# Step tables of a three-layer interaction network laid out anew, and the last tile's sum tree placed ahead of its last quad

### Which function is being tuned?

```python
# x: (512, 39, 16); w0: (39*39, 128); w1, w2: (39*128, 128)
x0 = x; xk = x
for idx, s in enumerate([128, 128, 128]):
    w = weights[idx].reshape(39, fk, s)      # fk = 39, then 128, 128
    out = einsum('bid,bjd,ijs->bsd', x0, xk, w) + biases[idx][None, :, None]
    outs.append(out)
    xk = out
return sum(concatenate(outs[1:], axis=1), axis=-1)
```

### Which lines change?

The tables of steps and engines get new numbers. One quad of tile 0 and one of tile 3 more go to VectorE, one of tile 4 fewer. Eight of the ten rests of w1 are made by VectorE (six before), and all ten roundings by ScalarE (eight before), at steps that tables name. GpSimd makes 3, 4 and 5 chunks of the pairs of groups 1, 2 and 3 (0, 6 and 7 before) and the rest of group 1's last chunk of pairs. In the last tile VectorE adds the eight lanes to two ahead of its last quad, which it then adds into these two lanes. The last product with the blocks is cut in two, in two banks; VectorE copies the first part and ScalarE the second, and the bias product of the second half of y2 stands ahead of it.

```diff
 SPLIT = [
-    "SVSSVSVSVS",
+    "SVSSVSVVVS",
     "SVVSSVSSVS",
+    "SVSSVVSSSV",
+    "SSVSSVSVVV",
+    "SSVSSSSSVV",
+    "SVSSSSVVVS",
     "SVSSSVVSSV",
-    "SVSSSVSVVS",
-    "SSVVSVSSSV",
-    "SVSSSSVSVV",
-    "SVSSSVVSVS",
-    "SVSVSSVSVV",
+    "SVSSSVVSVV",
 ]
+MERGED = len(VQ[NT - 1]) - 1
-G_LAST = [(0, F // 4), (F // 4, GC)]
+G_LAST = [(0, F // 3), (F // 3, GC)]
 PAIRS_STEP = [
     [],
-    [2, 4, 5, 6, 7, 9, 10],
-    [12, 15, 17, 18, 20, 22, 23],
-    [31, 32, 37, 38, 40, 43, 44],
+    [1, 3, 4, 5, 7, 9, 10],
+    [8, 16, 19, 22, 25, 26, 27],
+    [31, 32, 33, 34, 37, 41, 45],
 ]
 LAYER0_STEP = [
     [],
-    [6, 8, 9, 10, 11, 13, 17],
-    [23, 25, 27, 30, 31, 34, 35],
-    [42, 43, 45, 50, 51, 52, 54],
+    [8, 9, 10, 14, 15, 17, 18],
+    [22, 24, 28, 29, 32, 33, 34],
+    [43, 45, 50, 52, 53, 54, 56],
 ]
-LAST_STEP = [0, 11, 27, 50]
-H0_STEP = [0, 15, 33, 53]
-FOLD_STEP = [19, 26, 33, 42, 52, 64, 71]
-INTO_G_STEP = [25, 32, 39, 50, 62, 69, 76]
-LAST_POOL = []
+LAST_STEP = [0, 7, 29, 49]
+H0_STEP = [0, 15, 35, 55]
+FOLD_STEP = [21, 27, 35, 45, 51, 65, 73]
+INTO_G_STEP = [27, 32, 38, 49, 63, 73, 78]
+LAST_POOL = [1]
 PAIRS_POOL = [
     [],
-    [],
-    [0, 1, 2, 3, 4, 6],
-    [0, 1, 2, 3, 4, 5, 6],
+    [0, 2, 3],
+    [0, 2, 4, 6],
+    [0, 1, 4, 5, 6],
 ]
-W1_POOL = [1, 4, 5, 6]
-W1_ROUND_VECTOR = [2, 3]
-W1_AHEAD = 3
+W1_POOL = [4, 5]
+W1_ROUND_VECTOR = []
+W1_ROUND_STEP = [-1, -1, -1, -1, 0, 3, 5, 6, 6, 7]
+W1_SPLIT_STEP = [-1, -1, 1, 1, 1, 3, 5, 11, 11, 14]
...
+        bankl = [bankg, banks[0]]
...
             for n in range(2):
+                if n:
+                    act.wait_ge(s_g, NT + 1)
+                    nc.scalar.activation(*last_g_home(1), ACT.Copy).then_inc(s_gs, 1)
                 act.wait_ge(s_y, n + 1)
...
+            def merge(t, n):
+                lanes = slots[t % 2]
+                dve.wait_ge(s_q, Q_AT[t, NSUM[t]] + 1)
+                dve.wait_ge(s_v, V_DONE[t, VQ[t][n]])
+                done = 2 * TREE.index(t)
+                nc.vector.tensor_tensor(lanes[:, ACC:SUM, :], lanes[:, ACC:SUM, :], lanes[:, SUM:SLOTS, :],
+                                        ALU.add).then_inc(s_fp, 1)
+                dve.wait_ge(s_fp, done + 1)
+                nc.vector.tensor_tensor(lanes[:, 0:2, :], lanes[:, 0:2, :], lanes[:, 2:4, :], ALU.add).then_inc(s_fp, 1)
...
+                    merged = t == NT - 1 and n >= MERGED
+                    if t == NT - 1 and n == MERGED:
+                        merge(t, n - 1)
                     for m in range(WIDE[k]):
                         i = FIELD[k] + m
-                        part = slots[t % 2][:, ACC + m, :]
+                        part = slots[t % 2][:, ACC + (m % 2 if merged else m), :]
...
-            for lo, hi in G_LAST:
-                nc.vector.tensor_copy(gs[:, lo:hi, BC - BT:BC], g_bank(NT - 1)[:, lo:hi, :]).then_inc(s_gl, 1)
+            nc.vector.tensor_copy(*last_g_home(0)).then_inc(s_gl, 1)
...
+            def last_into_g():
+                pe.wait_ge(s_f, NT)
+                pe.wait_ge(s_gs, NT - 1)
+                for n, (lo, hi) in enumerate(G_LAST):
+                    nc.tensor.matmul(last_g(n), h1[:, :], xblk[:, NT - 1, BT * lo:BT * hi],
+                                     start=True, stop=True).then_inc(s_g, 1)
...
             pe.wait_ge(s_gs, HT)
+            y2_bias(0)
             y2_half(0)
-            into_g(NT - 1)
-            pe.wait_ge(s_gs, NT - 1)
+            pe.wait_ge(s_v, QI * (len(V_AT) - RING + 1))
+            y2_bias(1)
+            last_into_g()
             y2_half(1)
```

More of the change, by code:

```diff
@@ L263, in build @@
         s_gs = sem("g_copied")
-        s_gl = sem("last_g_parts_copied")
+        s_gl = sem("last_g_first_part_copied")
         s_y = sem("y2_half_ready")
@@ L329, in g_bank, with last_g, last_g_home @@
             return bankg[:, 0:BT * GC].rearrange("p (i b) -> p i b", i=GC)
+        def last_g(n):
+            lo, hi = G_LAST[n]
+            return bankl[n][:, 0:BT * (hi - lo)]
+        def last_g_home(n):
+            lo, hi = G_LAST[n]
+            return gs[:, lo:hi, BC - BT:BC], last_g(n).rearrange("p (i b) -> p i b", b=BT)
         def sub(eng, out, a, b):
@@ L415, in _ @@
                 sp.dma_start(w2s[:, pair_columns(j)], run(w2, pair_columns(j))).then_inc(s_w2, 16)
-            sp.wait_ge(s_gs, NT - 1)
-            sp.wait_ge(s_gl, len(G_LAST))
+            sp.wait_ge(s_gs, NT)
             sp.dma_start(y1, gs[:, F, :]).then_inc(s_out, 16)
@@ L473, in _ @@
             round_h0(0, 1)
-            round_w1(1)
-            round_w1(2)
-            round_w1(3)
+            for k in range(1, NQ):
+                if W1_ROUND_STEP[k] < 0:
+                    round_w1(k)
             act.wait_ge(s_w0p, len(W0SUMS) - 1)
@@ L501, in _ @@
                     a.then_inc(s_s, 1)
-                if t == 0 and k + 4 < NQ:
-                    round_w1(k + 4)
+                for q in range(NQ):
+                    if W1_ROUND_STEP[q] == u:
+                        round_w1(q)
                 if u in LAST_ROUND_AT:
@@ L534, in split_w1 @@
                     sub(nc.vector, wl[:, columns(k)], wf[:, columns(k)], wh[:, columns(k)]).then_inc(s_wv, 1)
+            def merge(t, n):
[7 more added lines that the diff above has]
+                nc.vector.tensor_tensor(lanes[:, 0:2, :], lanes[:, 0:2, :], lanes[:, 2:4, :], ALU.add).then_inc(s_fp, 1)
             def fold(t):
                 lanes = slots[t % 2]
-                dve.wait_ge(s_q, Q_AT[t, NSUM[t]] + 1)
-                dve.wait_ge(s_v, V_DONE[t, VQ[t][-1]])
[L542 to L548, removed]
+                if t in TREE:
+                    if t < NT - 1:
+                        merge(t, len(VQ[t]) - 1)
+                    dve.wait_ge(s_fp, 2 * TREE.index(t) + 2)
+                else:
+                    dve.wait_ge(s_q, Q_AT[t, NSUM[t]] + 1)
+                dve.wait_ge(s_v, V_DONE[t, VQ[t][-1]])
                 if t:
@@ L581, in _ @@
             split_h0(0, 0)
-            split_w1(1)
+            for k in range(1, NQ):
+                if W1_SPLIT_STEP[k] < 0 and k not in W1_ROUND_VECTOR:
+                    split_w1(k)
             split_h0(0, 1)
@@ L590, in _ @@
             for u, (t, k) in enumerate(STEPS):
-                if t == 0 and k + 2 < NQ:
-                    split_w1(k + 2)
+                for q in range(NQ):
+                    if W1_SPLIT_STEP[q] == u:
+                        split_w1(q)
                 if u in FOLD_AT:
@@ L605, in _ @@
                             dve.wait_ge(s_f, t - 1)
+                    merged = t == NT - 1 and n >= MERGED
+                    if t == NT - 1 and n == MERGED:
+                        merge(t, n - 1)
                     for m in range(WIDE[k]):
                         i = FIELD[k] + m
-                        part = slots[t % 2][:, ACC + m, :]
+                        part = slots[t % 2][:, ACC + (m % 2 if merged else m), :]
                         seed = prod[:, P_AT[t, 0] % PRODS, m * S:(m + 1) * S] if m < SHORT else b1t[:, :]
-                        if n:
+                        if merged and m < 2 and n == MERGED:
+                            dve.wait_ge(s_fp, 2 * len(TREE))
+                        elif merged:
+                            dve.wait_ge(s_v, V_DONE[t, k] - QI + m - 1)
+                        elif n:
                             dve.wait_ge(s_v, V_DONE[t, VQ[t][n - 1]] - QI + m + 1)
@@ L645, in _ @@
                 sum_w0(nc.gpsimd, pool.wait_ge, n).then_inc(s_w0p, 1)
-            for k in range(W1_AHEAD):
-                split_w1(k)
+            for k in range(NQ):
+                if W1_SPLIT_STEP[k] < 0:
+                    split_w1(k)
             pool.wait_ge(s_w0r, 1)
@@ L651, in _ @@
             for u, (t, k) in enumerate(STEPS):
-                if t == 0 and k + W1_AHEAD < NQ:
-                    split_w1(k + W1_AHEAD)
+                for q in range(NQ):
+                    if W1_SPLIT_STEP[q] == u:
+                        split_w1(q)
                 n = SQ[t].index(k) if k in SQ[t] else 0
@@ L717, in into_g, with y2_bias @@
                 nc.tensor.matmul(bankg[:, 0:BT * GC], h1[:, :], xblk[:, t, :], start=True, stop=True).then_inc(s_g, 1)
+            def last_into_g():
[4 more added lines that the diff above has]
+                                     start=True, stop=True).then_inc(s_g, 1)
+            def y2_bias(n):
+                nc.tensor.matmul(banky[n][0:HB, 0:S], times_d[:, 0:HB], b2r[:, :], start=True, stop=False)
             def y2_half(n):
-                nc.tensor.matmul(banky[n][0:HB, 0:S], times_d[:, 0:HB], b2r[:, :], start=True, stop=False)
                 for i in range(F):
-                    for m, (first, _) in enumerate(G_LAST):
-                        if n and i == first:
-                            pe.wait_ge(s_gl, m + 1)
+                    if n and i == G_LAST[0][0]:
+                        pe.wait_ge(s_gl, 1)
+                    if n and i == G_LAST[1][0]:
```

(1 more changed line is left out.)

### What did one profiled run look like?

How to read it: one execution, slowest core, us unless ns; L and a number is a source line. 1 busy time by engine, 2 the same in 40 slices (tenths; PEclk the granted TensorE clock), 3 DMA queues, 4 the chain that set the end, 5 groups by cost and what they waited for, 6 DMA issues and landing times.

```text
span 93.5 us, 1732 instructions; the slowest of 8 cores (91.9 to 93.5 us)
## 1 busy us (share of the span) xinstructions
PE 84.6 (91%) x506; PEld 65.6 (70%) x506; DVE 71.8 (77%) x187; ACT 61.8 (66%) x212; POOL 59.9 (64%) x59
## 2 busy tenths in 40 slices
PE   6989869499997999799999999999999999999860
PEld 2279648287864688488788888878887888867550
DVE  0148598699999943999999719999799963999532
ACT  2611551999719699658569937969987999960120
POOL 6007080894974999998964999990884795383000
PEclk9999999999888999999999999999999999999999
DMA  3899999999956999970000000000000000000010
GB/s 35 278 211 314 304 292 319 327 362 340 312 196 206 231 254 334 314 249 23 4 0 0 7 0 0 0 0 0 7 0 0 0 0 0 7 0 0 0 28 7
DMA packets 4829, 11.59 MB, mean 124 GB/s; under 512 B 827, under 2 KB 1444, under 8 KB 4820
## 3 DMA queue, kind: packets, MB, share of 16 engines
q1 hardware_dynamic: 4532, 10.96, 38.8%
q10 hardware_dynamic: 288, 0.52, 1.8%
HBM read 11.42 MB, written 0.07 MB: 123 GB/s over the span
## 4 chain that ended last, share of the span: by engine, by line
PE 41%; DVE 15%; ACT 11%; DMA 10%; POOL 7%; issue 6%; SPq 5%; POOLq 0%; DVEq 0%
DMA wf<-in_w 10%; ACT prod L499 7%; DVE slots L613 6%; POOL slots L668 6%; PE banks L678 5%; PE banks L681 5%; PE banks L677 5%; PE bankh L702 5%; PE bankv L677 5%; PE bankv L681 4%; PE bankv L678 4%; PE bankg L717 4%; ACT wh L457 3%; PE bankv L727 3%; DVE wl L333 3%
## 5 line engine op out<-in xcount | busy, mean ns | idle before, releaser
L499 ACT ACTIVATE prod<-banks,xc 128x128 f32<-128x128 f32 x180 | 49.8, 402 | 8.5 <-PE banks L681 7.9
L668 POOL TENSOR_TENSOR slots<-slots,prod 128x512 f32<-128x512 f32 x23 | 30.5, 1331 | 5.0 <-ACT prod L499 3.2
L613 DVE SCALAR_TENSOR_TENSOR slots<-bankv,xc,slots 128x128 f32<-128x128 f32 x100 | 27.1, 339 | 0.4 <-PE bankv L681 0.4
L677 PE MATMUL banks<-wh,h0h 128*128 128x512 f32 (+1 forms) x47 | 21.5, 458 | 0.7 <-ACT h0h L442 0.3
L681 PE MATMUL banks<-wh,h0l 128*128 128x512 f32 (+1 forms) x47 | 18.2, 388 | 0.0
L678 PE MATMUL banks<-wl,h0h 128*128 128x512 f32 (+1 forms) x47 | 18.1, 386 | 0.0
L664 POOL TENSOR_TENSOR slots<-prod 128x512 f32<-128x512 f32 x8 | 10.5, 1310 | 8.8 <-ACT prod L499 8.8
L555 DVE TENSOR_REDUCE h<-slots 128x128 f32<-128x1024 f32 x6 | 12.0, 1999 | 5.3 <-POOL slots L668 5.3
L677 PE MATMUL bankv<-wh,h0h 128*128 128x512 f32 x33 | 14.8, 449 | 1.4 <-POOL wl L333 0.8
L702 PE MATMUL bankh<-z,w0s 128*128 128x256 f32 (+2 forms) x50 | 14.1, 365 | 1.5 <-DVE z L367 1.4
L681 PE MATMUL bankv<-wh,h0l 128*128 128x512 f32 x33 | 13.0, 395 | 0.0
(11 more groups left out here) (64 smaller groups left out, 87.5 us busy)
## 6 DMA issues: line engine op xcount, KB each, us to landing
wf<-in_w SPq DMA_DIRECT2D x4, 512.0 KB, 10.3
w2s<-in_w SPq DMA_DIRECT2D x4, 512.0 KB, 10.4
x<-in_xz SPq DMA_DIRECT2D x3, 512.0 KB, 10.4
xblk<-in_xblocks SPq DMA_DIRECT2D x4, 320.0 KB, 13.5
x<-in_xz SPq DMA_DIRECT2D x3, 384.0 KB, 11.3
x<-in_xz SPq DMA_DIRECT2D x3, 256.0 KB, 12.1
prod<-in_w0pq ACTq DMA_DIRECT2D x2, 256.0 KB, 4.7
w2s<-in_w SPq DMA_DIRECT2D x1, 448.0 KB, 7.6
```

The source lines that it names most:

```text
L499: a = nc.scalar.activation(to[:, lane], banks[S_AT[t, k] % RING][:, lane], ACT.Copy, scale=xc[:, t, i:i + 1])
L613: nc.vector.scalar_tensor_tensor(out=part, in0=bankv[v % RING][:, m * S:(m + 1) * S], scalar=xc[:, t, i:i + 1], in1=part if n else seed, o ...
L668: nc.gpsimd.tensor_tensor(sums, sums, second, ALU.add).then_inc(s_q, 1)
L677: nc.tensor.matmul(o, ah, bh, start=start, stop=False)
```

### How long did it take before?

| | |
|---|---|
| time, median of 3 runs | 95.65 us (95.52 to 101.71) |
| the profiled execution, time | 95.27 us |
| its span on the slowest core | 93.5 us |
| TensorE busy | 84.6 us (91%) |
| VectorE busy | 71.8 us (77%) |
| ScalarE busy | 61.8 us (66%) |
| GpSimd busy | 59.9 us (64%) |
| rest of a quad of w1 on GpSimd, mean | 1318 ns |
| product of a lane on VectorE / on ScalarE, mean | 339 / 402 ns |
| sum of four lanes on GpSimd, mean | 1331 ns |

### What was expected?

TensorE's waits before about 39 us, with VectorE full, and the kernel's end were taken as the limits. Terms 0.6 + 0.3 + 0.4 = 1.3 us, taken as 1.1, gave 94.5 us, range 93.1 to 95.9 us.

### Faster or slower?

The kernel now needs 1.2% less time.

The changed kernel took 94.18, 94.36 and 94.52 us, the kernel before 95.43, 95.52 and 95.65 us beside it: 0.9876 of the time, with a 95% interval of 0.9843 to 0.991. Two further executions, 102.01 and 102.28 us, had two cores held at a mean granted clock of 0.83 and are left out, as the 101.71 us of before is. Measured again on another chip, over more executions, the ratio was 0.9946 (0.9907 to 0.9985): 94.47 against 95.05 us. The gain is 1.2 us by the first and 0.5 to 0.6 us by the second measurement, so between a half and one and a quarter per cent.

What follows compares the result with a forecast made beforehand.

Steps and rivals of the forecast that it cites:

- likeliest case: Whole kernel: a time within 2% of the kernel before, chance 0.69, against 0.26 for faster and 0.05 for slower.
- three terms: Gains summed: 0.6 us from rests of w1, 0.3 from the earlier tree, 0.4 from cutting the last product and copies.
- The rests: Stretch from 20 to 30 us: about half of TensorE's 1.4 us waiting for rests of w1 returns, 0.5 to 0.7 us.
- The clock: Stretch from 20 to 30 us: up to 1.4 us more if the granted clock kept its upper level.
- The end: After layer 1's last product: earlier tree 0.3 us, product and copies cut in two with earlier bias row 0.4 us.
- the tree ahead of the last quad: Last tile: summing eight lanes to two before VectorE's last quad gains 0.1 to 0.6 us, 0.3 in the sum.
- The product and the copies cut in two: Kernel end: two banks, two engines and an earlier bias row start the second half of y2 about 0.4 us sooner.
- The way to a slower kernel: First tiles: more work on full VectorE delays them over 2 us, about 97.8 us; slower by over 2% had chance 0.05.

### Why was the prediction right, and where its steps were not?

The main cause of the outcome is the new step tables, and not the new end: with the tables alone and the end of before the kernel took 94.08 us, the changed kernel 94.47 us and the kernel before 95.05 us on the same chip. The tables gain only with the new treatment of w1 among them: with w1 rounded and split as before and everything else new, the kernel took 1.0084 of the time before (1.0047 to 1.0121). The new treatment of w1 without the other tables was not run. The gain is small because one VectorE subtraction, the rest of w1's last quad (quad 9), lands beside a row of GpSimd sums: TensorE waits 1.6 to 1.8 us for it on seven of eight cores, and on the one core without that wait layer 1 ended 1.79 us or more ahead of all others.

- **The time.** Forecast were 94.5 us and a gain of 1.1 us; measured were 94.2 to 94.5 us and ratios of 0.9876 and, again, 0.9946. The range and the likeliest case held. That the sum came out right is in part luck: of its three terms one had the wrong sign and one was twice too large, and a gain of 0.45 us that it did not hold made up for them.
- **The rests, 0.5 to 0.7 us.** The forecast was that about half of 1.4 us of waiting for rests comes back. Only 0.6 us of that wait lay in the stretch from 20 to 30 us that the prediction looked at; the 0.8 us ended at 13.16 us. The last product of layer 1 started 0.75 us sooner on the slowest core (82.47 against 83.22 us), near the size forecast, but not by that way. Both waits went, and one of 1.7 us came, so the waits for these rests alone would have made it 0.3 us later. From its first to its last product layer 1 took 69.50 us on the slowest core in place of 72.25; no run shares this out between the tables and the clock. The picture of VectorE as merely full missed the wait that came: the rest of quad 9 took 3.55 us beside GpSimd and 1.32 us on one core of eight. Where it was short, the core's last product came at 79.73 us. Moved two steps earlier it took 4.55 to 4.57 us on all eight cores and the kernel 1.0316 of before; put behind the rests of quads 7 and 8 it was quick on seven cores, and on the eighth three such subtractions took 6.79 us and made the kernel 98.5 us. By the Trainium skill, page "SBUF — State Buffer", section "SBUF: two separate sides", a VectorE instruction with two SBUF inputs and a GpSimd one that reads SBUF contend for a shared pair of ports under an exclusive lock: whichever starts first has it for its whole instruction, and the other blocks. The traces agree that VectorE is blocked, but the stay is longer than one GpSimd instruction (3.55 and 4.57 us against 1.3 us).
- **The clock, up to 1.4 us kept apart from the sum.** In the profile before, all eight cores had a granted clock of 0.81 or 0.82 from 25 to 30 us, and a 512-column product took 0.43 us there against 0.39 us; the profile after has 1.00. But on the chip of the second measurement the kernel before had means of 0.98 to 1.00, took 95.05 in place of 95.52 us, and the gain shrank to 0.5 to 0.6 us. On a third chip it took 95.46 us at such clocks, so the chips differ by as much. The clock may have been part of the first gain; how much was not settled, as only one profile of the kernel before shows its windows.
- **The end, 0.7 us.** This is the step that failed. The prediction let the tree ahead of the last quad bring 0.1 to 0.6 us, though it had seen that the tree then needs GpSimd's last sum. Measured, it costs 0.55 us: from the last product of layer 1 to the second half of y2 it is 4.68 us with it and 4.13 us with the tree alone put back behind the quad. The prediction named the wait and said that the last quad follows the tree, but it did not add them up: a tree that starts at 84.4 to 84.7 us, 1.1 us of tree, 1.06 us for the four products of the last quad (a quarter of the 4.22 us that 16 took) and 0.29 us of fold end at 86.85 to 87.15 us, and the kernel before had its folded tile at 86.81 us. By its own rows the step could gain nothing. What stands behind a wait on one engine is delayed too: VectorE idled 0.76 us, nearly all of it with the quad's products ready, work it could have done in that time. The product and the copies cut in two, with the bias row computed earlier, were forecast at 0.4 us and brought 0.20 us (4.33 against 4.13 us): the second half of y2 starts 0.30 us sooner behind the product with the blocks, but the bias product ahead of it makes that product start 0.10 us later.
- **What the sum left out.** The tables alone shorten the end from 4.78 to 4.33 us, 0.45 us that no term of the prediction held. By the timelines it is the new place of the fold of tile 6 that frees VectorE ahead of the end: the kernel before stood there 2.26 us for GpSimd with a finished quad behind, and the new one does not wait; that place alone was not tried. The 0.45 and 0.20 us less the 0.55 us are the 0.10 us by which the whole end got shorter.
- **The way to a slower kernel, 97.8 us,** by a VectorE that delays the first tiles, did not come, but it was near: one number of a step table changed, quad 9's rest two steps earlier, made the kernel 3% slower through that engine.

### What carries over to other kernels?

Ahead of a wait, put the work whose operands are there: a reduction moved forward "off the path" is lost when its last input comes late and it blocks what stands behind it in the same queue. Place a VectorE instruction with two SBUF operands where GpSimd has no row of work, and look at its duration on every core; the time of an eight-core kernel is that of the core that draws the worst case. When a sum of terms comes out right, measure the terms one by one before you trust them.

### What did the runs show of the hardware?

- A subtraction of 128x512 on VectorE takes 0.69 us alone, and 1.3, 3.55 or 4.57 us beside back-to-back GpSimd sums of 1.3 us. It passed over several ends of GpSimd instructions: with quad 9's rest two steps earlier it began at 24.61 us and ended at 29.18 us, and a product and three sums of GpSimd had ended in between. Why it gets in at one such end and not at another is open.
- The same program had both cases in one execution: 1.32 us on one core and 3.54 to 3.67 us on seven; in a variant 2.43 us on core 0 and 6.79 us on core 3. When it began does not decide it alone: in two executions of the changed kernel it was short (1.10 to 1.41 us) where it began 0.43, 0.52 and 0.74 us after the start of a GpSimd sum, and long (3.53 to 3.67 us) at 0.63 and at 0.73 to 0.76 us. No run isolated what does.
- The cores of a die do not share one granted clock, but in the profile before cores 0 and 1, 2 and 3, 4 and 5, and 6 and 7 went together: from 30 to 35 us cores 4 and 5 had 0.81, cores 6 and 7 1.00.
- TensorE's granted clock fell to its lower level after idle times of the same length on some cores and not on others. In the repeat of the changed kernel core 0 idled 1.80 us for the rest of quad 9 and had a mean of 0.66 from 30 to 35 us, core 2, without that wait, 1.00:

```profile
30.00:35.00 5.00, 5.00 (x19) 3.85 (x17) 4.75 (x13) 3.35 (x13) 3.37 (x4) 0.66 1.01 347
```

```profile
30.00:35.00 5.00, 4.86 (x22) 4.05 (x22) 3.89 (x9) 3.84 (x15) 4.65 (x5) 1.00 1.01 344
```

  The wait alone does not decide it: five other cores of that execution waited 1.78 or 1.79 us for the same rest and had 1.00. Where the clock falls, a wait of TensorE costs more than its own length: core 0 is the slowest of that execution, with 92.4 us against 91.5 to 91.9 us of those five.
